# Three-scale attention: the sum with the positions writes the tokens in class order, queries and keys read them back in token order, and ScalarE's reordering copy is left out

## The chip, the cores and the metric

The kernel runs on one core of a Trainium2 chip. Times are device microseconds (us) of one launch; the figure compared is the median of several runs. A trace comes from one execution under the hardware profiler, and every row shown here is from such an execution. The engines are PE (matrix products; PEld is its loading of weights), DVE (VectorE), ACT (ScalarE) and POOL (GpSimd). Each works through its own list of instructions in the order written and waits at semaphores for the others.

## The reference, cut to what matters

The network is a chain of six parts over 256 images of 49 tokens and 128 channels: window attention, a convolutional attention, a token attention, an expert layer, the three-scale attention and a second expert layer. The change is in the three-scale attention alone:

```
def _L3_attn_ref(x, Wq, bq, Wk, bk, Wv, bv):
    x = x + _positional_encoding(s, d)[None]
    q = x @ Wq + bq
    k = x @ Wk + bk
    v = x @ Wv + bv
    for sc in (1, 2, 4):
        kh, vh = k[:, ::sc], v[:, ::sc]          # by heads, 8 heads of 16
        w = softmax(qh @ kh^T * HD ** -0.5)
        outs.append(w @ vh)
    out = mean(outs)
...
t = t + _L3_attn_ref(_ln_t(t), ...)
t = t + _L3_ffn_ref(_ln_t(t), ...)
```

The keys of the scales 2 and 4 are subsets of the keys of scale 1, so one set of exponentials serves all three, if sums can be taken by the remainder of the token's number modulo 4.

## The kernel before, in words

All activations stay in one SBUF tensor X of 128 channels by 256 x 49 tokens, float32 throughout. The phase `scales_dispatch_phase` works on 32 groups of 8 images (T = 392 tokens of a group), and a group is four pairs of images. Beside the attention it normalises finished rows for the expert layer, chooses two experts for each row and scatters the rows to memory (the `Dispatch` object `d`; its tiles begin with `d_`, and the PSUM bank `scales_sorted` is its own).

There is no scheduler. Each engine has a `body(s)` written by hand, called once for each step s, with four quarters p = 0 to 3, one pair of images in each. Groups are in flight at several depths at once: in step s the layer norm is made for group s + 2 or s + 3, the scores for pairs of group s and s + 1, the turned probabilities and the values for groups s - 3 and s - 2.

The path of one group, with the lines of the profile: PE centres it (L1299, tile `scales_cen`), ACT squares it (L1648), PE takes the variance (L1308), ACT takes the logarithm (L1666) and, first in p = 0, the inverse root (L1673, `inverse`). DVE multiplies (L1459, `norm`, into `scales_xn`, 8 images of 52 places, of which 49 are used) and in p = 1 adds the positions in place (L1469, `position`). In p = 1 PE makes queries and keys from `scales_xn` (L1315 and L1324), which ACT evacuates (L1682, and four times L1691). One step later ACT copies `scales_xn` into `scales_xv` (L1657, `arrange`), where the tokens of an image stand by class: class r holds the tokens r, r + 4, r + 8 and so on, 13 places each, 52 in all. From `scales_xv` PE makes the values (L1338), two steps after that.

Each quarter also has: PE's four transposes of probabilities (L1375, `turn`), the last of which stands behind a wait for DVE to have read the scores bank; the scores (L1350); the products with the values (L1392); DVE's maximum by class (L1479) and subtraction (L1483); ACT's exponential (L1702) and its evacuation of the transposes (L1735, `turned`); POOL's multiplication of the probabilities (L1614). Once a step ACT evacuates the values (L1745, `v_out`, in p = 1, behind the evacuation of the transposes), DVE takes the statistics of the finished rows (L1024 and L1030, behind PE's L888), and POOL makes the shares of the scales (L1605, behind ACT's L1727).

Of the kernel before, what the change touches and what calls it, by code (L numbers as in the profile page):

```python
# [19 lines left out]
ALU = mybir.AluOpType  # L20
ACT = mybir.ActivationFunctionType
AX_X = mybir.AxisListType.X

C = 128
N = 49
IMAGES = 256
GI = 8
T = GI * N
# [3 lines left out]
HD = 16  # L32
# [19 lines left out]
def due(count):  # L52


    assert isinstance(count, int) or count.min_val > 0, "a wait that could be for nothing"
    return not isinstance(count, int) or count > 0
# [1117 lines left out]
def scales_dispatch_phase(nc, sh, weights, kind, e, wsplit, rows_dram):  # L1174
# [8 lines left out]
    CLASSES, PLACES = 4, 13  # L1183
    KEYS = CLASSES * PLACES
# [3 lines left out]
    with ExitStack() as ctx:  # L1188
        def sb(name, shape, dt=F32):
            return ctx.enter_context(nc.sbuf_tensor(f"scales_{name}", shape, dt))  # L1190
# [4 lines left out]
        def ps(name, shape):  # L1195
            return ctx.enter_context(nc.psum_tensor(f"scales_{name}", shape, F32))

        sem = ctx.enter_context(PhaseSemaphores(nc, "scales"))

        cps = ps("cen", [C, 512])  # L1200
        ko, sorted_ = ps("ko", [C, 512]), ps("sorted", [C, 512])
# [4 lines left out]
        ptps = ps("ptps", [C, 512])  # L1206
        ops_ = ps("ops", [C, 512])

        place = cps[:, 400:400 + N]

        w, b_in, _, _ = weights
        b_use = sb("b_use", [C, 8])
        sq, rs = sb("sq", [C, T]), sb("rs", [C, T])
        xn = [sb(f"xn{i}", [C, GI, KEYS]) for i in range(2)]
        xv = [sb(f"xv{i}", [C, GI, KEYS]) for i in range(4)]
        qt = [sb(f"qt{i}", [C, T]) for i in range(2)]
        kbd = [sb(f"kbd{i}", [C, GI, HP, N]) for i in range(2)]
# [13 lines left out]

        wready, zeroed, marked, placed = sem("weights_ready"), sem("zeroed"), sem("marked"), sem("placed")
        mean_done, sq_done, var_done, ln_done, rs_done = sem("centred"), sem("squared"), sem("variance"), sem("logvar"), sem("rstd")
        xn_done, pos_done, xv_done = sem("normed"), sem("positioned"), sem("by_class")
        q_mm, k_mm, q_done, k_done = sem("q_mm"), sem("k_mm"), sem("q_out"), sem("k_out")
        v_mm, v_done = sem("v_mm"), sem("v_out")
        s_mm, max_done, sub_done, exp_done, sum_done = sem("s_mm"), sem("maxed"), sem("shifted"), sem("exped"), sem("summed")
# [13 lines left out]
        def chunk(s, ahead):  # L1251
            c = s.g + ahead
            return c if 0 <= c < len(d.chunks) else None
# [16 lines left out]
        def by_class(t):  # L1270

            return t[:, :, 0:KEYS].rearrange("q h (r j) -> q h r j", r=CLASSES)

        def by_place(t):

            return t[:, :, 0:KEYS].rearrange("q h (j r) -> q h r j", r=CLASSES)
# [8 lines left out]
        def _(pe):  # L1285
# [24 lines left out]
            def queries(at):  # L1310
                g = at.g
                if not at.exists():
                    return
                pe.wait_ge(pos_done, g + 1)
                pe.matmul(cps[:, 0:T], w[:, 0:C], xn[at.r % 2][:, :, 0:N], start=True, stop=True).then_inc(q_mm, 1)  # L1315

            def keys(at):
                g = at.g
                if not at.exists():
                    return  # L1320
                pe.wait_ge(pos_done, g + 1)
                if due(g):
                    pe.wait_ge(k_done, g)
                pe.matmul(ko[:, 0:T], w[:, C:2 * C], xn[at.r % 2][:, :, 0:N], start=True, stop=True).then_inc(k_mm, 1)  # L1324

            def tokens(at):

                g = at.g
                if not at.exists():
                    return  # L1330
                pe.wait_ge(xv_done, g + 1)
                pe.wait_ge(ln_done, min(g + 4, NG))
                if due(g):
                    pe.wait_ge(v_done, g)
                wv = w[:, 2 * C:3 * C].rearrange("c (h r d) -> c r h d", r=2, d=HD)
                for b in range(GI):
                    for r in range(2):
                        last = pe.matmul(vps[B1 * r:B1 * r + KEYS, b, :], xv[at.r][:, b, :], wv[:, r],  # L1338
                                         start=True, stop=True, skip_group_check=True)
                last.then_inc(v_mm, 1)  # L1340
# [96 lines left out]
        def _(dve):  # L1437
# [5 lines left out]
            for t in xn:  # L1443
                dve.memset(t[:, :, N:KEYS], 0.0).then_inc(zeroed, 1)
            dve.memset(sps[0:R, :, N:KEYS], NOWHERE).then_inc(zeroed, 1)
            dve.tensor_copy(place, sh.pos[:, :]).then_inc(placed, 1)
            dve.tensor_scalar(w[:, 2 * C:3 * C], w[:, 2 * C:3 * C], 1.0 / SCALES, None, ALU.mult).then_inc(wready, 1)
            d.prepare(dve)
            dve.wait_ge(zeroed, ZEROED)
# [1 line left out]
            def norm(at):  # L1451
                g = at.g
                if not at.exists():
                    return
                dve.wait_ge(rs_done, g + 1)
                if due(g - 1):
                    dve.wait_ge(k_mm, g - 1)
                    dve.wait_ge(xv_done, g - 1)
                dve.tensor_tensor(xn[at.r % 2][:, :, 0:N], cps[:, 0:T].rearrange("c (b n) -> c b n", n=N),  # L1459
                                  rs[:, :].rearrange("c (b n) -> c b n", n=N), ALU.mult).then_inc(xn_done, 1)  # L1460

            def position(at):

                if not at.exists():
                    return
                v = xn[at.r % 2][:, :, 0:N]
                dve.wait_ge(xn_done, at.g + 1)
                dve.wait_ge(placed, 1)
                dve.tensor_tensor(v, v, place[:, None, :].to_broadcast([C, GI, N]), ALU.add).then_inc(pos_done, 1)  # L1469

            def shift(at, p, n):

# [162 lines left out]
        def _(act):  # L1635
# [11 lines left out]
                    act.wait_ge(var_done, g)  # L1647
                act.activation(sq[:, :], cps[:, 0:T], ACT.Square).then_inc(sq_done, 1)  # L1648

            def arrange(at):  # L1650

                if not at.exists():
                    return
                act.wait_ge(pos_done, at.g + 1)
                if due(at.g - 3):
                    act.wait_ge(v_mm, at.g - 3)
                act.activation(by_class(xv[at.r]), by_place(xn[at.r % 2]), ACT.Copy).then_inc(xv_done, 1)  # L1657

            def logvar(at):
                g = at.g  # L1660
                if not at.exists():
# [13 lines left out]
            def q_out(at):  # L1675
                g, j = at.g, at.r % 2
                if not at.exists():
                    return
                act.wait_ge(q_mm, g + 1)
                if due(g * PAIRS - PAIRS):  # L1680
                    act.wait_ge(s_mm, g * PAIRS - PAIRS)
                act.activation(qt[j][:, :], cps[:, 0:T], ACT.Identity, bias=b_use[:, 0:1], scale=HD ** -0.5).then_inc(q_done, 1)  # L1682

            def k_out(at, ranks):

                g, j = at.g, at.r % 2
                if not at.exists():
                    return
                act.wait_ge(k_mm, g + 1)
                for r in ranks:  # L1690
                    last = act.activation(kbd[j][:, :, r, 0:N], ko[:, 0:T].rearrange("c (b n) -> c b n", n=N), ACT.Identity,  # L1691
                                          bias=b_use[:, 4 + r:5 + r], scale=sh.kmask[:, r:r + 1])
                if HP - 1 in ranks:
                    last.then_inc(k_done, 1)
# [53 lines left out]
            def body(s):  # L1748
                c = chunk(s, -4)
                for p in range(PAIRS):  # L1750
                    if p == 0:
                        inverse(s.ahead(2))
                        k_out(s.ahead(1), (3,))
                    if p == 2:
                        q_out(s.ahead(2))
                    expo(*pair(s, p, 1))
                    if p == 1 and c is not None:
                        d.rstd(act, c)
                    if p == 2 and c is not None:
                        d.gate(act, c)  # L1760
                    turned(*pair(s, p, -9))
                    if p == 2:
                        inverses(s.ahead(-1))
                    if p == 0:
                        arrange(s.ahead(1))
                        lowered(s.ahead(-1))
                    if p == 1:
                        v_out(s.ahead(-1))
                        if c is not None:
                            act.wait_ge(d.scaled, c + 1)  # L1770
                            d.norm(act, c)
                    if p == 2:
                        square(s.ahead(3))
                        k_out(s.ahead(2), (0,))
                    if p == 3:
                        k_out(s.ahead(2), (1, 2))
                        logvar(s.ahead(3))
                        if c is not None:
                            d.names(act, c)
                            d.second(act, c)  # L1780
                        if due(s.g) and s.g % 3 == 0 and s.g // 3 <= EXPERTS:
                            d.split_high(act, s.g // 3 - 1)
# [1064 lines left out]
```

## Time and profile before

| | |
|---|---|
| median of three runs | 2124.78 us (2123.56 to 2136.17) |
| the profiled execution, its own time | 2129.76 us |
| its span in the profile | 2128.0 us |
| mean granted clock of PE | 0.916 |
| busy over the span | PE 81%, DVE 73%, ACT 67%, POOL 67% |

The busy shares are over the whole program. The phase with the change stands between about 1121 and 1660 us; its loop proper, with `scales_xn` being made once a step, runs from 1133 to 1568 us, and only rows of that stretch say what bounds it. What the time outside the span holds (1.76 us of the profiled execution) is not touched here.

### The profile page before, as it was taken

To read this page: it belongs to the slowest core of one execution; us is meant where nothing else is said; L and a number is where in the kernel's file an instruction comes from. 1 tells how busy PE (TensorE), PEld (TensorE's weight loads), DVE (VectorE), ACT (ScalarE), POOL (GpSimd) and SP (SyncE) were. 2 spreads that over 40 slices of the span, in tenths; PEclk is the share of its full clock that TensorE was granted. 3 is DMA by queue.
4 is the path that set the end of the run, shared out by engine and by line. 5 is a ranking of instruction groups with operands and counts; after the bars stand their busy time and mean duration, and the time that the engine had idled before them with its cause. 6 is when DMAs were issued, how large, how long until landed. Compare 5 with 4: busy or idle time off the path is not lost. (4 is left out here: it accounts for less than half of the span.)

```text
span 2128.0 us, 52272 instructions
## 1 busy us (share of the span) xinstructions
PE 1718.2 (81%) x16077; PEld 1191.8 (56%) x16077; DVE 1546.5 (73%) x4552; ACT 1423.0 (67%) x3231; POOL 1425.9 (67%) x1538
## 2 busy tenths in 40 slices
PE   6999999799999467777745887887775599999973
PEld 3555555588877345555532454544444477777753
DVE  5888888578887656666644888888884588888854
ACT  5777777488888445555504989899874477777750
POOL 3556556358888747777771588888878377667665
PEclk9999999699999789999956999999986799999985
DMA  6100000221111256666561111211101577777738
GB/s 117 26 0 0 0 0 1 72 70 46 46 44 48 83 161 183 176 171 182 156 246 31 37 60 60 85 63 50 54 30 39 197 234 229 235 226 227 232 118 361
DMA packets 162928, 233.72 MB, mean 110 GB/s; under 512 B 60032, under 2 KB 122741, under 8 KB 155278
## 3 DMA queue, kind: packets, MB, share of 16 engines
q1 hardware_dynamic: 134382, 170.16, 26.8%
q0 software_dynamic: 26880, 52.27, 7.3%
q10 hardware_dynamic: 1440, 8.59, 1.0%
q8 instruction: 105, 1.72, 0.4%
q14 instruction: 121, 0.99, 0.2%
HBM read 155.37 MB, written 79.23 MB: 110 GB/s over the span
## 5 line engine op out<-in xcount | busy, mean ns | idle before, releaser
L2603 POOL DMA_INDIRECT expert_out<-moe_yr,moe_to x448 | 494.4, 1104 | 246.8 <-issue 124.0
L1154 POOL DMA_INDIRECT expert_rows<-d_row,d_pos x392 | 383.9, 979 | 105.6 <-issue 92.8
L2518 ACT ACTIVATE moe_ah<-moe_hps,moe_w 128x512 f32<-128x512 f32 (+1 forms) x336 | 230.4, 686 | 203.2 <-PE moe_hps L2468 197.5
L2559 DVE TENSOR_TENSOR moe_hl<-moe_ah,moe_hh 128x512 fp32r<-128x512 f32 (+1 forms) x336 | 236.0, 702 | 94.4 <-ACT moe_hh L2523 88.5
L1375 PE MATMUL scales_ptps<-ident,scales_pr 113*128 113x113 f32 x512 | 98.6, 293 | 102.1 <-DVE scales_sc L1483 51.0
L550 POOL TENSOR_TENSOR window_pr<-window_pr,window_rc 113x392 f32<-113x392 f32 x128 | 108.9, 851 | 107.4 <-DVE window_rc L494 107.4
L2466 PE MATMUL moe_hps<-moe_xh,moe_w 128*128 128x512 f32 (+1 forms) x336 | 137.9, 410 | 36.1 <-DMA moe_w<-moe_split 29.5
L1375 PEld LDWEIGHTS scales_ptps<-ident,scales_pr 113*128 113x128 f32 x512 | 60.3, 148 | 151.9 <-POOL scales_pr L1614 64.4
L2478 PE MATMUL moe_yps<-moe_hh,moe_w 128*128 128x512 f32 (+1 forms) x336 | 143.7, 428 | 0.9 <-DVE moe_hl L2559 0.9
L538 POOL TENSOR_TENSOR window_sc<-window_sc,window_mx 113x392 f32<-113x392 f32 x128 | 107.8, 842 | 49.6 <-DVE window_mx L468 48.5
L2468 PE MATMUL moe_hps<-moe_xh,moe_w 128*128 128x512 f32 (+1 forms) x336 | 133.9, 398 | 0.0
L2467 PE MATMUL moe_hps<-moe_xl,moe_w 128*128 128x512 f32 (+1 forms) x336 | 133.7, 398 | 0.0
L2479 PE MATMUL moe_yps<-moe_hl,moe_w 128*128 128x512 f32 (+1 forms) x336 | 133.6, 398 | 0.0
L2480 PE MATMUL moe_yps<-moe_hh,moe_w 128*128 128x512 f32 (+1 forms) x336 | 133.4, 397 | 0.0
L2454 PE MATMUL moe_xps<-ident,moe_xb 128*128 128x128 f32 x448 | 72.9, 287 | 73.0 <-DMA moe_xb<-expert_rows 72.9
L657 ACT ACTIVATE window_pt<-window_ptps 128x452 f32<-128x452 f32 x128 | 69.8, 545 | 90.7 <-PE window_ptps L334 90.6
L1614 POOL TENSOR_TENSOR scales_pr<-scales_pr,scales_fac 113x416 f32<-113x416 f32 x128 | 114.2, 905 | 4.5 <-DVE scales_fac L1521 2.4
L2454 PEld LDWEIGHTS moe_xps<-ident,moe_xb 128*128 128x128 f32 x448 | 53.5, 145 | 104.6 <-DMA moe_xb<-expert_rows 96.1
L2523 ACT ACTIVATE moe_hh<-moe_ah 128x512 fp32r<-128x512 f32 (+1 forms) x168 | 106.1, 632 | 5.3
L2557 DVE CAST moe_hh<-moe_ah 128x512 fp32r<-128x512 f32 (+1 forms) x168 | 87.0, 518 | 28.3 <-ACT moe_ah L2518 28.0
L2466 PEld LDWEIGHTS moe_hps<-moe_xh,moe_w 128*128 128x128 f32 (+1 forms) x336 | 61.2, 182 | 69.0 <-DMA moe_w<-moe_split 46.5
L1735 ACT ACTIVATE scales_pt<-scales_ptps 128x452 f32<-128x452 f32 x128 | 69.6, 543 | 45.1 <-PE scales_ptps L1375 44.2
(283 smaller groups left out, 5062.3 us busy)
## 6 DMA issues: line engine op xcount, KB each, us to landing
moe_w<-moe_split SPq DMA_DIRECT2D x56, 1026.5 KB
moe_xb<-expert_rows SPq DMA_DIRECT2D x112, 264.0 KB, 3.1
moe_w<-moe_split SPq DMA_DIRECT2D x56, 449.5 KB
c_yy<-expert_out SPq DMA_DIRECT2D x28, 448.0 KB
final_yy<-expert_out SPq DMA_DIRECT2D x28, 448.0 KB
expert_out<-moe_yr,moe_to POOLq DMA_INDIRECT x448
X<-in_x SPq DMA_DIRECT2D x32, 196.0 KB, 2.8
expert_rows<-d_row,d_pos POOLq DMA_INDIRECT x392
```

The lines of the kernel that those rows point to most:

```text
L1154: pool.indirect_dma_start(out=self.rows_dram, out_offset=bass.IndirectOffsetOnAxis(ap=self.pos[j][:, i, k:k + 1], axis=0), in_=self.row[j] ...
L1375: last = pe.transpose(ptps[:, hp * R:(hp + 1) * R], pr[at.r][p][:, 2 * hp:2 * hp + 2, :].rearrange("q h k -> q (h k)"), ident[0:R, 0:R])
L2454: last = pe.transpose(xps[:, t * C:(t + 1) * C], xb[b % NX][:, t, 0:C], ident[:, :])
L2466: pe.matmul(out, ww[:, W1H + k * P:W1H + (k + 1) * P], xh[j][:, :], start=True, stop=False)
L2467: pe.matmul(out, ww[:, W1H + k * P:W1H + (k + 1) * P], xl[j][:, :], start=False, stop=False)
L2468: pe.matmul(out, ww[:, W1L + k * P:W1L + (k + 1) * P], xh[j][:, :], start=False, stop=True).then_inc(h_mm, 1)
L2478: pe.matmul(out, ww[0:P, W2H + k * C:W2H + (k + 1) * C], high, start=(k == 0), stop=False)
L2479: pe.matmul(out, ww[0:P, W2H + k * C:W2H + (k + 1) * C], low, start=False, stop=False)
L2480: pe.matmul(out, ww[0:P, W2L + k * C:W2L + (k + 1) * C], high, start=False, stop=(k == K - 1)).then_inc(y_mm, 1)
L2518: act.activation(ah[n % NH][0:P, :], hps[n % 3][0:P, :], func, bias=bias(b, k)[0:P]).then_inc(h_done, 1)
L2559: dve.tensor_tensor(hl[n % NH][0:P, :], ah[n % NH][0:P, :], hh[n % NH][0:P, :].bitcast(F32), ALU.subtract).then_inc(hl_done, 1)
L2603: pool.indirect_dma_start(out=y_dram, out_offset=bass.IndirectOffsetOnAxis(ap=to[j][:, t:t + 1], axis=0), in_=yr[j][:, t, :], in_offset=No ...
```

## The change: what it does

`position` no longer adds in place. It reads `scales_xn` and the positions in token order and writes the sum straight into `scales_xv`, class by class: successive elements go to places 13 elements (52 bytes) apart. The padding places are now summed too, so the instruction has 416 elements where it had 392, and the positions bank gets three zero places at its end. ACT's `arrange` goes. Queries and keys read `scales_xv` through a pattern that puts the tokens back in order (step 13 elements inside a token's four, then 1), with 416 columns where there were 392, into PSUM banks of which 8 x 52 columns are now used; their evacuations read 49 of each 52. `norm` waits for the sum of the group before last instead of for its keys and its copy; `position` waits for the values of a group that are four back.

```diff
+        def in_order(t):
+            return t[:, :, 0:KEYS].rearrange("q h (r j) -> q h j r", r=CLASSES)
+        def tokens_of(bank):
+            return bank[:, 0:WIDE].rearrange("c (b n) -> c b n", n=KEYS)[:, :, 0:N]
...
-                pe.matmul(cps[:, 0:T], w[:, 0:C], xn[at.r % 2][:, :, 0:N], start=True, stop=True).then_inc(q_mm, 1)
+                pe.matmul(cps[:, 0:WIDE], w[:, 0:C], in_order(xv[at.r]), start=True, stop=True).then_inc(q_mm, 1)
...
-                pe.matmul(ko[:, 0:T], w[:, C:2 * C], xn[at.r % 2][:, :, 0:N], start=True, stop=True).then_inc(k_mm, 1)
+                pe.matmul(ko[:, 0:WIDE], w[:, C:2 * C], in_order(xv[at.r]), start=True, stop=True).then_inc(k_mm, 1)
...
                 if due(g - 1):
-                    dve.wait_ge(k_mm, g - 1)
-                    dve.wait_ge(xv_done, g - 1)
+                    dve.wait_ge(pos_done, g - 1)
...
-                v = xn[at.r % 2][:, :, 0:N]
                 dve.wait_ge(xn_done, at.g + 1)
-                dve.wait_ge(placed, 1)
-                dve.tensor_tensor(v, v, place[:, None, :].to_broadcast([C, GI, N]), ALU.add).then_inc(pos_done, 1)
+                if due(at.g - 3):
+                    dve.wait_ge(v_mm, at.g - 3)
+                dve.wait_ge(placed, 2)
+                dve.tensor_tensor(in_order(xv[at.r]), xn[at.r % 2][:, :, :].rearrange("c b (j r) -> c b j r", r=CLASSES),
+                                  place[:, :].rearrange("c (j r) -> c j r", r=CLASSES)[:, None, :, :].to_broadcast([C, GI, PLACES, CLASSES]),
+                                  ALU.add).then_inc(pos_done, 1)
...
-            def arrange(at):
-
-                if not at.exists():
-                    return
-                act.wait_ge(pos_done, at.g + 1)
-                if due(at.g - 3):
-                    act.wait_ge(v_mm, at.g - 3)
-                act.activation(by_class(xv[at.r]), by_place(xn[at.r % 2]), ACT.Copy).then_inc(xv_done, 1)
...
-                act.activation(qt[j][:, :], cps[:, 0:T], ACT.Identity, bias=b_use[:, 0:1], scale=HD ** -0.5).then_inc(q_done, 1)
+                act.activation(qt[j][:, :].rearrange("c (b n) -> c b n", n=N), tokens_of(cps), ACT.Identity, bias=b_use[:, 0:1], scale=HD ** -0.5).then_inc(q_done, 1)
...
-                    last = act.activation(kbd[j][:, :, r, 0:N], ko[:, 0:T].rearrange("c (b n) -> c b n", n=N), ACT.Identity,
+                    last = act.activation(kbd[j][:, :, r, 0:N], tokens_of(ko), ACT.Identity,
...
-                        arrange(s.ahead(1))
                         lowered(s.ahead(-1))
```

ACT's list at the start of a step, from the inverse root of the layer norm to the evacuation of the values, before:

```order
L1673 ACTIVATE scales_rs<-scales_rs 128x392
L1691 ACTIVATE scales_kbd<-scales_ko,scales_b_use,kmask 128x8x49
L1702 ACTIVATE scales_pr_1<-scales_sc 113x8x52
L1735 ACTIVATE scales_pt<-scales_ptps 128x452
L1657 ACTIVATE scales_xv<-scales_xn 128x416
L1711 ACTIVATE scales_ef<-scales_low 113x256
L1702 ACTIVATE scales_pr_2<-scales_sc 113x8x52
L955 ACTIVATE d_drs<-d_mv,eps 128x3
L957 ACTIVATE d_drs<-d_drs 128x3
L1735 ACTIVATE scales_pt<-scales_ptps 128x452
L1745 ACTIVATE scales_vbd<-scales_vps 52x32x16 x2
```

and the same piece of the changed kernel, whose lines are numbered three higher:

```order
L1676 ACTIVATE scales_rs<-scales_rs 128x392
L1694 ACTIVATE scales_kbd<-scales_ko,scales_b_use,kmask 128x8x49
L1705 ACTIVATE scales_pr_1<-scales_sc 113x8x52
L1738 ACTIVATE scales_pt<-scales_ptps 128x452
L1714 ACTIVATE scales_ef<-scales_low 113x256
L1705 ACTIVATE scales_pr_2<-scales_sc 113x8x52
L955 ACTIVATE d_drs<-d_mv,eps 128x3
L957 ACTIVATE d_drs<-d_drs 128x3
L1738 ACTIVATE scales_pt<-scales_ptps 128x452
L1748 ACTIVATE scales_vbd<-scales_vps 52x32x16 x2
```

One row is gone, the copy between the first evacuation of transposes and L1711; nothing else changed places. On DVE the same stretch reads, before,

```order
L1459 TENSOR_TENSOR scales_xn<-scales_cen,scales_rs 128x8x49
L1024 BN_STATS d_dst<-scales_sorted 128x6 x3
L1030 BN_AGGR d_mv<-d_dst 128x2 x3
L1469 TENSOR_TENSOR scales_xn<-scales_xn,scales_cen 128x8x49
L1479 TENSOR_REDUCE scales_mx<-scales_sps 113x32
L1483 TENSOR_TENSOR scales_sc<-scales_sps,scales_mx 113x416
```

and now

```order
L1468 TENSOR_TENSOR scales_xn<-scales_cen,scales_rs 128x8x49
L1024 BN_STATS d_dst<-scales_sorted 128x6 x3
L1030 BN_AGGR d_mv<-d_dst 128x2 x3
L1479 TENSOR_TENSOR scales_xv<-scales_xn,scales_cen 128x8x13x4
L1491 TENSOR_REDUCE scales_mx<-scales_sps 113x32
L1495 TENSOR_TENSOR scales_sc<-scales_sps,scales_mx 113x416
```

The sum with the positions keeps its place between the statistics and the maximum; its target and its shape (13 x 4 inside an image) are others.

## Rows read from the trace of the kernel before

**Rows 1.** Windows: stretch, us, busy us (instructions) of PE PEld DVE ACT POOL, clock, DMA.

```profile
1400.00:1500.00 100.00, 77.86 (x1112) 47.77 (x1111) 85.42 (x300) 88.76 (x229) 82.77 (x98) 0.97 0.17 56
```

**Rows 2.** Who waited for whom, 1195 to 1555 us: total us, times, longest.

```profile
DVE scales_xn L1459 <- ACT scales_rs L1673: 25.0, 25, 1.9
...
ACT scales_pt L1735 <- PE scales_ptps L1375: 19.8, 27, 1.7
```

**Rows 3.** ACT in order of time, one step: start, us, instruction, idle before.

```profile
1403.55 0.52 ACT L1673 ACTIVATE scales_rs<-scales_rs 128x392 f32<-128x392 f32 x1
...
1404.54 0.54 ACT L1702 ACTIVATE scales_pr<-scales_sc 113x416 f32<-113x416 f32 x1
...
1405.40 0.97 ACT L1657 ACTIVATE scales_xv<-scales_xn 128x416 f32<-128x416 f32 x1
1406.26 0.41 ACT L1711 ACTIVATE scales_ef<-scales_low 113x256 f32<-113x256 f32 x1
...
1408.26 0.55 ACT L1735 ACTIVATE scales_pt<-scales_ptps 128x452 f32<-128x452 f32 x1 [0.72 <-PE scales_ptps L1375]
1409.19 1.20 ACT L1745 ACTIVATE scales_vbd<-scales_vps 52x512 f32<-52x512 f32 x2 [0.38 <-PE scales_ops L1392]
...
1413.67 0.48 ACT L1648 ACTIVATE scales_sq<-scales_cen 128x392 f32<-128x392 f32 x1
...
1418.40 0.54 ACT L1673 ACTIVATE scales_rs<-scales_rs 128x392 f32<-128x392 f32 x1
```

**Rows 4.** DVE in the same step, p = 0 and 1.

```profile
1404.10 0.57 DVE L1459 TENSOR_TENSOR scales_xn<-scales_cen,scales_rs 128x392 f32<-128x392 f32 x1 [0.53 <-ACT scales_rs L1673]
1405.17 0.69 DVE L1024 BATCH_NORM_STATS2 d_dst<-scales_sorted 128x6 f32<-128x128 f32 x3 [0.50 <-PE scales_sorted L888]
...
1406.13 0.53 DVE L1469 TENSOR_TENSOR scales_xn<-scales_xn,scales_cen 128x392 f32<-128x392 f32 x1
1406.58 0.58 DVE L1479 TENSOR_REDUCE scales_mx<-scales_sps 113x32 f32<-113x416 f32 x1
1407.20 0.59 DVE L1483 TENSOR_TENSOR scales_sc<-scales_sps,scales_mx 113x416 f32<-113x416 f32 x1
```

**Rows 5.** PE in the same step, p = 1 and the start of p = 2.

```profile
1407.93 0.29 PE L1375 MATMUL scales_ptps<-ident,scales_pr 113*128 113x113 f32 x1 [0.53 <-DVE scales_sc L1483]
...
1408.64 0.38 PE L1392 MATMUL scales_ops<-scales_pt,scales_vbd 128*32 128x49 f32 x16
1408.95 0.93 PE L1315 MATMUL scales_cen<-scales_xn,scales_w 128*128 128x392 f32 x2
1409.71 0.82 PE L1324 MATMUL scales_ko<-scales_xn,scales_w 128*128 128x392 f32 x2
...
1411.53 0.32 PE L1375 MATMUL scales_ptps<-ident,scales_pr 113*128 113x113 f32 x1 [0.70 <-DVE scales_sc L1483]
...
1412.26 0.93 PE L1299 MATMUL scales_cen<-X,centre_w 128*128 128x392 f32 x2
```

**Rows 6.** DVE by form, whole program: count, busy us, mean ns, idle before.

```profile
L2582 DVE TENSOR_TENSOR moe_yr<-moe_tps,moe_gate 128x512 f32<-128x512 f32 x112 | 75.9, 678 | 2.0 <-PE moe_tps L2487 2.0
...
L2724 DVE TENSOR_TENSOR final_whole<-final_xt,final_z 128x896 f32<-128x896 f32 x14 | 24.6, 1757 | 30.4 <-POOL final_z L2707 30.4
...
L1459 DVE TENSOR_TENSOR scales_xn<-scales_cen,scales_rs 128x392 f32<-128x392 f32 x32 | 18.2, 569 | 42.2 <-ACT scales_rs L1673 42.2
...
L1469 DVE TENSOR_TENSOR scales_xn<-scales_xn,scales_cen 128x392 f32<-128x392 f32 x32 | 17.2, 538 | 0.3
```

**Rows 7.** PE's weight loads by form, 2091 to 2092.3 us.

```profile
L2716 PEld LDWEIGHTS final_xt<-ident,X 128*128 128x128 f32 x7 | 0.9, 215 | 0.9 <-DVE final_whole L2724 0.9
```

**Rows 8.** Windows of that tile alone: PE, PEld and DVE busy, granted clock, DMA.

```profile
2091.00:2092.30 1.30, 1.13 (x7) 0.94 (x7) 0.91 (x1) 1.00 1.01 411
```

**Rows 9.** PE's weight loads by form, 1700 to 1900 us.

```profile
L2454 PEld LDWEIGHTS moe_xps<-ident,moe_xb 128*128 128x128 f32 x116 | 14.5, 140 | 4.0
```

**Rows 10.** Who waited for whom while the loop fills, 1130 to 1180 us.

```profile
ACT scales_qt L1682 <- PE scales_cen L1315: 8.9, 4, 3.0
```

More of the change, by code:

```diff
@@ L1207, in scales_dispatch_phase @@
         ops_ = ps("ops", [C, 512])
-        place = cps[:, 400:400 + N]
+        WIDE = GI * KEYS
+        place = cps[:, WIDE:WIDE + KEYS]
         w, b_in, _, _ = weights
@@ L1233, in scales_dispatch_phase @@
         mean_done, sq_done, var_done, ln_done, rs_done = sem("centred"), sem("squared"), sem("variance"), sem("logvar"), sem("rstd")
-        xn_done, pos_done, xv_done = sem("normed"), sem("positioned"), sem("by_class")
+        xn_done, pos_done = sem("normed"), sem("positioned")
         q_mm, k_mm, q_done, k_done = sem("q_mm"), sem("k_mm"), sem("q_out"), sem("k_out")
@@ L1330, in tokens @@
                     return
-                pe.wait_ge(xv_done, g + 1)
+                pe.wait_ge(pos_done, g + 1)
                 pe.wait_ge(ln_done, min(g + 4, NG))
@@ L1445, in _ @@
             dve.memset(sps[0:R, :, N:KEYS], NOWHERE).then_inc(zeroed, 1)
-            dve.tensor_copy(place, sh.pos[:, :]).then_inc(placed, 1)
+            dve.tensor_copy(place[:, 0:N], sh.pos[:, :]).then_inc(placed, 1)
+            dve.memset(place[:, N:KEYS], 0.0).then_inc(placed, 1)
             dve.tensor_scalar(w[:, 2 * C:3 * C], w[:, 2 * C:3 * C], 1.0 / SCALES, None, ALU.mult).then_inc(wready, 1)
```

## The prediction

> **What bounds the kernel now.** I read the windows of the loop first, then the waits, then one step in order of time on each engine. The windows make ACT the fullest engine: 88.8 us of 100, against 85.4 on DVE, 82.8 on POOL and 77.9 on PE [rows 1]. By that view alone, a copy taken off ACT is worth its whole time. The waits say otherwise. In 360 us with 25 norms DVE sits idle before every norm until ACT's inverse root is there, 25.0 us in all, and ACT sits idle before its evacuation of transposes until PE has them, 27 times, 19.8 us in all [rows 2]. Two engines that wait for each other once a step form a ring, and what counts is what lies on it.
>
> One step, from 1403.55 us, shows the ring. ACT's inverse root starts at 1403.55 and takes 0.52 [rows 3], so it ends at 1404.07. DVE then runs the norm at 1404.10, the statistics at 1405.17 (after 0.50 of waiting for PE's L888), the sum with the positions at 1406.13, the maximum at 1406.58 and the subtraction at 1407.20, which ends at 1407.79 [rows 4]. PE's last transpose of p = 1 waits for that subtraction and runs at 1407.93 [rows 5]. ACT's evacuation follows at 1408.26, after 0.72 us of idling, PE's products with the values at 1408.64, and ACT's evacuation of the values at 1409.19, after 0.38 more [rows 3, 5]. From there ACT works through its list to the next inverse root at 1418.40. So the ring has two parts: 1404.07 to 1409.19, where DVE and PE lead and ACT's own work only fills the time, and 1409.19 to 1418.94, where ACT leads. The copy stands at 1405.40, in the first part. I followed the ring through the other steps from 1186 us on: the order is the same, and ACT idles before the evacuation of p = 1 in every one of them, 1.7 us at the longest [rows 2].
>
> **What the change removes.** The copy occupies ACT from 1405.40 to 1406.26, 0.86 us a step, 27.5 us over 32 groups [rows 3]. What follows it until the wait at 1408.26 (L1711, one exponential, two small ones) starts earlier, and ACT waits longer for the same transposes. The idle time becomes 0.72 + 0.86 = 1.58 us, and the transposes come no sooner, since DVE's list up to the subtraction has no wait for anything ACT does between its inverse root and that point. The gain is therefore put at nothing. Its cover is DVE's sum, maximum and subtraction; if that cover were gone, it would be the 27.5 us. The two waits of norm that go cost nothing either: each of the 25 norms waits for ACT alone [rows 2]. The new wait of the sum, for the values of a group four back, is for products issued a step before; queued behind it would be the maximum, the subtraction, and with them PE and ACT, but it is satisfied a whole step early.
>
> **What it adds on DVE.** The sum grows from 392 to 416 elements and writes with a step of 52 bytes. On contiguous operands 392 elements take 569 ns and 512 take 678 [rows 6], 0.91 ns for each more, so the 24 elements cost 0.02 us. For the step, the nearest row is the last stage's sum, which reads contiguously and writes 896 elements with a step of 49 elements: 1757 ns [rows 6]. Contiguous, it would be 678 + 384 x 0.91 = 1027, so the step costs 730 ns, 0.81 for each element. The new sum is then 538 + 22 + 416 x 0.81 = 899 ns, 0.36 us over the 538 of now. The lower bound is 0.02 us, a step that costs nothing. The upper takes ACT's copy, which reads 416 elements at a step of 16 bytes in 0.97 us where an exponential of as many takes 0.54 [rows 3]: 1.03 ns an element, 0.45 us. I take 0.36, since that row is of the same engine and differs from a plain sum in its writes alone. Nothing hides it: the sum lies on the ring between statistics and maximum, and everything behind it (maximum, subtraction, the last transpose, ACT's evacuations) moves by the same amount. Over 32 groups it is 11.6 us, between 0.6 and 14.4. While the loop fills, the sum leads to queries for which ACT waits [rows 10], so the first groups count too.
>
> **What it adds on PE.** A product in float32 is two instructions; queries start at 1408.95 and keys at 1409.71 [rows 5], so one instruction streams 392 columns in 0.38 us, 0.97 ns a column. The 24 columns more make 4 x 0.023 = 0.09 us a step. What a step of 52 bytes costs in the streamed operand, no row here shows. The nearest is PE's own weight load, in which 128 rows at a step of 49 elements take 215 ns [rows 7] at a granted clock of 1.00 [rows 8], and contiguous ones 140 [rows 9]: 0.59 ns each. That would be 4 x 416 x 0.59 = 0.98 us a step, 1.07 with the width. From below it is nothing; from above, ACT's 1.03 ns give 1.71, 1.80 with the width.
>
> How much is covered? After the keys PE idles 0.70 us before the last transpose of p = 2 [rows 5]. If it comes later than that, the next centring comes later too. It would end at 1412.26 + 0.93 = 1413.19, and ACT squares it at 1413.67 [rows 3, 5], 0.48 us of slack; only then is ACT's part of the ring delayed. The cover is 1.18 us, so at PE's own price the queries and keys are hidden, and at 1.03 ns they would add 1.80 - 1.18 = 0.62 us a step, 17 us over the 27 steps with transposes. In the four groups of the filling, ACT waits for queries [rows 10]: two instructions at 0.27 us each make 2 us, between 0.2 and 3.6; I take 1, since half of that time looks idle enough to hide it.
>
> One rule is set against these rows. The Trainium skill (Advanced Engine Details and Errata, section SBUF Cachelines) says that SBUF works in lines of 16 bytes and that an access pattern with a new line at every element pays for it. By that rule each of the new patterns is a bad one, the sum's write and both streamed reads. [...]
>
> ACT's evacuations read runs of 49 from places of 52 now, with as many elements; I put them at no change, since the four for the keys already work in runs of 49.
>
> **The sum.** Profiled execution: 2129.8 + 11.6 + 1 = 2142.4 us. It ran 5.0 us above the median of the three runs, 2124.8, so the median goes to 2137.4; I say 2137, 0.6% slower, with bounds of its own from 2124.8 + 0.6 + 0.2 = 2126 to 2124.8 + 14.4 + 3.6 = 2143. A measurement of this kernel can hardly tell a difference under 1% (21 us) from none.
>
> **The rivals.** *ACT's list is the bound after all.* For it: the fullest engine [rows 1]. Then the 27.5 us come off whole, 2097 us, and the sum's 0.36 us hides in DVE's waiting. Against it: ACT's waits for PE in the very quarter behind the copy. The chance is 8 in 100.
>
> *Queries and keys read at a step become the bound.* They stand ahead of the transposes of p = 2, the centring and so ACT's squaring. This decides from 1.18 us a step, that is from (1.18 - 0.09) / (4 x 416) = 0.66 ns a column. At ACT's 1.03 ns it adds 17 us: 2124.8 + 11.6 + 3.6 + 17 = 2157, slower by 1.5%. For it: both engines that show such a pattern pay more than 0.66. Against it: PE's own loads pay 0.59, and PE can overlap one instruction with the next. It is the case that the rule of the skill points to. The chance is 25 in 100.
>
> *The step costs nothing on DVE.* The last stage's long sum would be slow for another reason, such as its PSUM operand over two banks. Then the ring keeps its length, 2126 us, no change. The chance is 12 in 100; the forecast keeps 55.
>
> **Chances and range.** Faster by over 1% is the first rival, 0.08. Slower by over 1% (above 2146) is most of the second, with a little of the forecast, 0.25. The rest, 0.67, is within 1%. The range goes from 2123, just under the case without a price, to 2157, the second rival at ACT's price.
>
> **What will show it.** The sum, now into the class tile, at about 0.90 us where it was 0.54; ACT's idling before the evacuation of transposes grown by about 1.2 us a step (0.86 + 0.36), and the period of the step up by about 0.36; queries and keys longer, but with PE still waiting before the last transpose of p = 2. The forecast is wrong if the sum stays under 0.6 us, if ACT squares later because the centring comes later, or if the period shrinks, which would say that ACT's list was on the path.

## The result, and the profile after

The changed kernel takes 2133.97 us (median of 19 runs, 2130.93 to 2140.23) against 2125.64 for the kernel before in the same sittings (19 runs, 2120.0 to 2136.17). The ratio is 1.0037, 95% interval 1.0026 to 1.0047: 8 us slower, less than the 12 forecast. The profiled execution has a span of 2132.3 us. Here and below a ratio leaves out single executions that ran far longer at a lower granted clock: one of `e_none` (2181 us, clock 0.79) and one of `e_write` (2275 us, clock 0.72).

The windows of the loop, as in [rows 1], show what went from ACT and what came to PE:

```profile
1400.00:1500.00 100.00, 82.06 (x1069) 44.61 (x1071) 86.89 (x289) 84.94 (x230) 81.23 (x97) 1.00 0.17 55
```

ACT falls from 88.8 to 84.9, PE rises from 77.9 to 82.1, DVE from 85.4 to 86.9. The waits, 1195 to 1555 us, as in [rows 2]:

```profile
ACT scales_pt L1738 <- PE scales_ptps L1384: 42.3, 34, 2.2
...
DVE scales_xn L1468 <- ACT scales_rs L1676: 23.9, 24, 1.9
```

ACT's waiting for transposes doubles, from 19.8 to 42.3 us. The 22.5 us more are about what the copy took (25 times 0.86 is 21.5): its time has become idle time. DVE still waits for ACT before every norm.

One step in order of time, of the same kind as the step of [rows 3 to 5]. First ACT, up to the inverse root of three steps later:

```profile
1408.01 0.55 ACT L1676 ACTIVATE scales_rs<-scales_rs 128x392 f32<-128x392 f32 x1
...
1413.05 0.55 ACT L1738 ACTIVATE scales_pt<-scales_ptps 128x452 f32<-128x452 f32 x1 [1.70 <-PE scales_ptps L1384]
1414.07 1.19 ACT L1748 ACTIVATE scales_vbd<-scales_vps 52x512 f32<-52x512 f32 x2 [0.48 <-PE scales_ops L1401]
...
1418.57 0.50 ACT L1660 ACTIVATE scales_sq<-scales_cen 128x392 f32<-128x392 f32 x1
...
1423.32 0.55 ACT L1676 ACTIVATE scales_rs<-scales_rs 128x392 f32<-128x392 f32 x1
...
1452.01 0.55 ACT L1676 ACTIVATE scales_rs<-scales_rs 128x392 f32<-128x392 f32 x1
```

then DVE:

```profile
1409.73 0.70 DVE L1024 BATCH_NORM_STATS2 d_dst<-scales_sorted 128x6 f32<-128x128 f32 x3 [0.57 <-PE scales_sorted L888]
...
1410.69 0.85 DVE L1479 TENSOR_TENSOR scales_xv<-scales_xn,scales_cen 128x416 f32<-128x416 f32 x1
1411.37 0.57 DVE L1491 TENSOR_REDUCE scales_mx<-scales_sps 113x32 f32<-113x416 f32 x1
1411.98 0.59 DVE L1495 TENSOR_TENSOR scales_sc<-scales_sps,scales_mx 113x416 f32<-113x416 f32 x1
```

and PE:

```profile
1412.72 0.29 PE L1384 MATMUL scales_ptps<-ident,scales_pr 113*128 113x113 f32 x1 [0.76 <-DVE scales_sc L1495]
...
1413.74 1.66 PE L1324 MATMUL scales_cen<-scales_xv,scales_w 128*128 128x416 f32 x2
1415.22 1.59 PE L1333 MATMUL scales_ko<-scales_xv,scales_w 128*128 128x416 f32 x2
1416.63 0.57 PE L1384 MATMUL scales_ptps<-ident,scales_pr 113*128 113x113 f32 x4
...
1417.61 0.93 PE L1308 MATMUL scales_cen<-X,centre_w 128*128 128x392 f32 x2
```

This step takes 1423.32 - 1408.01 = 15.31 us; before it took 1418.40 - 1403.55 = 14.85 [rows 3]. The 0.46 us can be followed from start to start around the ring: inverse root to sum 2.68 after 2.58, sum to subtraction 1.29 after 1.07, subtraction to ACT's evacuation 1.07 after 1.06, that to the values' evacuation 1.02 after 0.93, and from there to the next inverse root 9.25 after 9.21. The sum is half of the loss, though its duration grew by 0.32: the maximum behind it starts 0.17 us before its end. PE now waits nowhere between the keys and the centring; the 0.70 us of [rows 5] are used up.

The next two steps tell what the forecast had not seen. They take 1452.01 - 1423.32 = 28.69 us. The kernel before took, from 1418.40 [rows 3] to

```profile
1447.08 0.52 ACT L1673 ACTIVATE scales_rs<-scales_rs 128x392 f32<-128x392 f32 x1
```

28.68 us. PE's clock was 0.95 in that stretch, but the next two such steps, from 1461.92 to 1490.60 at 1.00, take 28.68 as well. The sum and the products are as long as in the step above, and there is no loss in two steps of three.

In the first of the two POOL sets the pace, and it does so through DVE. POOL splits its half of the weights there (L1016, 2.37 us, from 1462.20 before and from 1423.58 after), so its products come late. Two small instructions of DVE then take long, L1060 (0.16 to 0.17 us in the steps on either side) and L1072 (0.25 to 0.29 there). Before, in the step from 1461.92:

```profile
1467.60 0.39 DVE L1060 TENSOR_TENSOR d_gap<-d_top 128x3 f32<-128x3 f32 x1
...
1470.79 1.26 DVE L1072 TENSOR_TENSOR d_pick<-iota,d_idx 128x48 f32<-128x48 f32 x1
```

```profile
1467.02 0.91 POOL L1614 TENSOR_TENSOR scales_pr<-scales_pr,scales_fac 113x416 f32<-113x416 f32 x1
...
1471.08 0.90 POOL L1614 TENSOR_TENSOR scales_pr<-scales_pr,scales_fac 113x416 f32<-113x416 f32 x1
```

and after, in the step from 1423.32:

```profile
1428.69 0.70 DVE L1060 TENSOR_TENSOR d_gap<-d_top 128x3 f32<-128x3 f32 x1
...
1432.19 1.26 DVE L1072 TENSOR_TENSOR d_pick<-iota,d_idx 128x48 f32<-128x48 f32 x1
```

```profile
1428.42 0.91 POOL L1626 TENSOR_TENSOR scales_pr<-scales_pr,scales_fac 113x416 f32<-113x416 f32 x1
...
1432.47 0.91 POOL L1626 TENSOR_TENSOR scales_pr<-scales_pr,scales_fac 113x416 f32<-113x416 f32 x1
```

Each of the four ends 0.06 or 0.07 us behind the product of POOL that runs beside it, and at the same time from the step's inverse root in both kernels, 6.07 and 10.13 us. From the sum to the subtraction the step is 0.24 us longer (1.31 for 1.07), and at the end of L1060 that is gone. Why DVE is held is not shown, only that it ends with POOL. In the second of the two steps (13.74 us for 13.73) nothing of this is seen; there the growth goes where the values' evacuation follows the subtraction (2.02 us for 2.15) and in the rest of the step (8.37 for 8.46).

The filling does lose. The first six inverse roots start, before, between

```profile
1133.16 0.53 ACT L1673 ACTIVATE scales_rs<-scales_rs 128x392 f32<-128x392 f32 x1
...
1186.31 0.53 ACT L1673 ACTIVATE scales_rs<-scales_rs 128x392 f32<-128x392 f32 x1
```

and after, between

```profile
1131.23 0.53 ACT L1676 ACTIVATE scales_rs<-scales_rs 128x392 f32<-128x392 f32 x1
...
1188.18 0.53 ACT L1676 ACTIVATE scales_rs<-scales_rs 128x392 f32<-128x392 f32 x1
```

that is 53.15 and 56.95 us, 3.8 more. The loss goes on for three more steps. Windows over the first eight steps and over the 23 behind them, before:

```profile
1133.16:1225.71 92.55, 70.62 (x746) 36.64 (x746) 65.92 (x170) 73.48 (x166) 32.93 (x45) 0.86 0.07 24
1225.71:1565.36 339.65, 269.23 (x3749) 164.49 (x3749) 291.13 (x1013) 302.10 (x790) 277.86 (x330) 0.95 0.18 60
```

and after:

```profile
1131.23:1230.04 98.81, 76.39 (x746) 36.97 (x746) 68.05 (x170) 67.70 (x160) 32.56 (x45) 0.85 0.06 21
1230.04:1571.45 341.41, 286.63 (x3749) 158.64 (x3749) 299.70 (x1012) 284.22 (x767) 278.78 (x330) 0.98 0.18 60
```

So of the 8.0 us that lie between the first and the last inverse root, 6.3 fall into the first eight steps. In the 23 behind them the two executions differ by only 1.8 us, but not at one clock: it was 0.95 before and 0.98 after. (The two spans differ by 4.3 us, since what lies outside this stretch ran 3.7 us shorter in the execution of the changed kernel.) ACT waits 12.1 us for queries in the filling, where it waited 8.9 [rows 10]:

```profile
ACT scales_qt L1685 <- PE scales_cen L1324: 12.1, 4, 3.8
```

That is no measure of the longer reads: `e_none` below, which has neither step of 52 bytes, waits 11.8 us there. The growth comes with the copy's going.

### The profile page after: what moved, and what is told of

Same layout as the page of the kernel before. It is cut to its first block and busy times, and to the rows that moved or that the text cites. A ratio compares the mean times of both kernels' runs of the same rounds, so it can differ in the third digit from the quotient of the medians.

```text
span 2132.3 us, 52213 instructions
## 1 busy us (share of the span) xinstructions
PE 1747.5 (82%) x16077; PEld 1189.2 (56%) x16077; DVE 1557.2 (73%) x4553; ACT 1397.8 (66%) x3199; POOL 1427.6 (67%) x1538
## 5 line engine op out<-in xcount | busy, mean ns | idle before, releaser
L1384 PE MATMUL scales_ptps<-ident,scales_pr 113*128 113x113 f32 x512 | 88.8, 285 | 85.1 <-POOL scales_pr L1626 45.5
L2559 DVE CAST moe_hh<-moe_ah 128x512 fp32r<-128x512 f32 (+1 forms) x168 | 86.9, 517 | 27.1 <-ACT moe_ah L2520 26.8
```

What stands on the lines that cost most here:

```text
L1384: last = pe.transpose(ptps[:, hp * R:(hp + 1) * R], pr[at.r][p][:, 2 * hp:2 * hp + 2, :].rearrange("q h k -> q (h k)"), ident[0:R, 0:R])
```

## The experiments

The layout of waits repeats every three steps, because in every third ACT splits expert weights at the end of a step (L946, 1.07 us) and POOL does its half in the next (L1016, 2.37 us). So three steps are the unit to compare, and only stretches at a granted clock of 1.00, since in each execution PE falls to its lower level (1.2 GHz) here and there, for some us, and these places differ from run to run (in the kernel before, the three steps from 1256.06 to 1300.55 take 44.49 us at a mean of 0.92). A window over exactly three steps, from one inverse root to the third after it, gives the period as its length and the clock with it. Before and after:

```profile
1447.08:1490.60 43.52, 33.26 (x489) 20.11 (x489) 38.13 (x133) 39.72 (x105) 34.85 (x43) 1.00 0.15 53
```

```profile
1408.01:1452.01 44.00, 36.58 (x489) 20.11 (x489) 39.11 (x132) 37.09 (x101) 36.53 (x44) 1.00 0.20 65
```

The first numbers after the stretch are its length and PE's busy time: 43.52 and 44.00, so 0.48 us in three steps at the full clock, some 4 us over the steps behind the filling. With the filling that is more than the 8 us measured; the whole times hold stretches at the lower clock too, in other places of each kernel, so the two do not add up to it exactly.

Theory: the ring of the prediction, with POOL as a second pace. After its splitting POOL is late, and engines wait for its products in places that take up a longer sum, in two steps of three. Rivals: the copy's going gives time back, which hides part of the loss; or all of the loss is PE's reads.

**Each step of 52 bytes by itself.** Three kernels without the copy: neither step, the write's alone, the reads' alone.

```diff
 e_none, e_read: the sum writes xv as it stands
-dve.tensor_tensor(in_order(xv[at.r]), ...
+dve.tensor_tensor(xv[at.r][:, :, :], xn[at.r % 2][:, :, :], place[:, None, :].to_broadcast([C, GI, KEYS]), ALU.add)
 e_none, e_write: queries and keys read xv as it stands
-pe.matmul(cps[:, 0:WIDE], w[:, 0:C], in_order(xv[at.r]), ...
+pe.matmul(cps[:, 0:WIDE], w[:, 0:C], xv[at.r][:, :, :], ...
```

> The changed kernel with both steps of 52 bytes taken out: the sum writes contiguously, queries and keys read contiguously; ScalarE's copy stays away. It leaves out the reordering into classes, so values stand in the wrong places. It times what the copy's going is worth alone. Ring theory (the copy stood beside the chain, in time that ScalarE idles): within 2 us of the kernel before. Rival (the copy's going gives time back, and the rest of the change eats it): 4 to 10 us faster than before; if ScalarE's list were the bound, 27 us faster.

> The changed kernel with the step of 52 bytes in the sum's write alone; queries and keys read contiguously, so they take tokens in class order. Ring theory with a late POOL (two of three steps hold waits for POOL that absorb the longer sum): 5 x 0.23 us while the loop fills and 9 x 0.23 later, about 3 us slower than before. Ring in every step: 32 x 0.23 to 32 x 0.32, 7 to 10 us. Rival (all is due to PE's reads): no change. Sum at 0.85 us in each.

> The changed kernel with the step of 52 bytes in the reads of queries and keys alone; the sum writes contiguously, so the tokens that are read stand in the wrong order. Ring theory with a late POOL: queries later by 0.72 us in the first four or five steps, 3 us, and about 0.13 us in every third step later, together 4 us slower than before. Rival (all is due to PE's reads): 8 us slower. Rival (the reads are hidden everywhere): no change. Queries and keys at 0.88 us an instruction in each, the sum at 0.55.

Measured against the kernel before: e_none 1.0011 (1.0000 to 1.0023), e_write 1.0047 (1.0026 to 1.0067), e_read 1.0022 (1.0008 to 1.0036). The sum takes 561 ns where it writes contiguously and 855 with the step; the keys' instruction 883 with the reading step. Three steps at a clock of 1.00, in the order e_none, e_write, e_read:

```profile
1405.48:1449.02 43.54, 33.48 (x489) 20.13 (x489) 38.49 (x132) 37.02 (x101) 36.53 (x44) 1.00 0.20 66
```

```profile
1393.76:1437.72 43.96, 33.48 (x489) 20.13 (x489) 39.10 (x132) 36.91 (x101) 36.49 (x44) 1.00 0.20 66
```

```profile
1454.20:1497.86 43.66, 36.73 (x489) 20.16 (x489) 38.65 (x132) 37.16 (x102) 35.19 (x42) 1.00 0.16 54
```

Without either step the copy's going is worth nothing over three steps: 43.54 against 43.52, and the kernel is no faster, so the rival that lets it give time back is out. (Step by step it is not the same: 15.04, 14.96 and 13.54 us, where the kernel before takes 14.84, 14.95 and 13.73.) The write costs 0.42 us in three steps, the reads 0.12, though they occupy PE for 36.73 - 33.48 = 3.25 us more. The 0.42 stand almost alone in one step: e_write takes 15.38, 14.97 and 13.61. In the second DVE's L1060 starts 5.16 us behind the inverse root in e_none and 5.37 in e_write, takes 0.92 and 0.72, and ends at 6.08 and 6.09: the longer sum only shortens the time for which DVE is held. So at the full clock the loss of the steady loop is mostly the write, and nearly all of PE's longer work is covered.

While the loop fills both count. The first eight steps take 92.55 us before, 93.58 in e_none and 96.22 in e_read, at mean clocks of 0.86, 0.86 and 0.87, so the reads cost 2.6 there; the changed kernel's 98.81, at 0.85, leave 2.6 for the write. (e_write's 91.39 ran at 0.91 and cannot be set beside them.)

Whole times agree with this for e_read: 5 us slower, 4 expected, and "hidden everywhere" is out. Its interval (1.7 to 7.7) stays under the 8 of the other rival. For e_write they do not: 10 us slower (5.5 to 14), where 3 were expected. By that number alone the rival "ring in every step", 7 to 10 us, would hold; its steps speak against it, since only one of three is longer. Its executions scatter from 2123.4 to 2143.9 us, and the profiled one is the shortest of all. What makes them scatter stays open.

**POOL's lateness.** Both kernels with POOL's splitting cut from 1024 to 64 columns in this phase; POOL sets both tiles of the low halves to zero once, ahead of the loop.

```diff
+n = self.e.half if self.e is MOE2 else 64
-dve.tensor_tensor(self.wl[x % 2][:, :], self.raw[x % 2][:, :], ...
+dve.tensor_tensor(self.wl[x % 2][:, 0:n], self.raw[x % 2][:, 0:n], ...
```

> The kernel before, with POOL's splitting of expert weights (L1016, 2.37 us in every third step of this phase) cut to 64 of 1024 columns; the rest of the low halves of the last layer's weights is left at zero. Theory (a late POOL makes two of three steps wait): the three steps of 43.5 us become about 42, 14 us faster than the kernel before. Rival (POOL's splitting is beside the path): within 2 us of it.

> The changed kernel with the same cut on POOL. Theory (the late POOL absorbs the longer sum in two of three steps): without it every step pays 0.23 us and more, so this one stands 12 to 13 us over the kernel before with the same cut, against 8 without the cut. Rival (the absorbing has to do with something else, or the sum's growth is simply smaller): the distance stays at 8 us or below.

Measured against the kernel before: p_before 0.9958 (0.9941 to 0.9975), p_after 1.0043 (1.0027 to 1.0059). The distance between the pair is 0.0085, 18 us, where it was 8. Three steps of p_before, then of p_after:

```profile
1398.70:1441.12 42.42, 33.23 (x489) 20.12 (x489) 37.01 (x133) 39.37 (x104) 34.46 (x44) 1.00 0.21 68
```

```profile
1408.61:1452.07 43.46, 36.39 (x489) 20.12 (x489) 37.74 (x132) 36.85 (x102) 34.51 (x44) 1.00 0.21 66
```

With the splitting cut the change costs 1.04 us in three steps instead of 0.48. The mean of 0.35 is the price that the forecast had put on every step, but that is chance: the steps take 14.94, 13.77 and 13.71 us in p_before and 15.38, 13.71 and 14.37 in p_after, so one grows by 0.44, one not at all and one by 0.66. Of the 0.66, 0.38 lie ahead of the sum, from the inverse root to the statistics (1.73 us for 1.35); PE's transposes wait 1.48 us for POOL's product there, 0.90 in p_before. In the second step DVE's L1061 and L1073 (L1060 and L1072 above) are no longer held, 0.17 and 0.31 us in p_before, 0.17 and 0.36 in p_after; it is 1.2 us shorter in both kernels, but shows no loss all the same. So with POOL's splitting gone more of the loss is seen, but not in the step that the splitting had held, and what delays the start of the third step is not shown. That POOL is late in fewer steps shows in its own waits for the shares, 26 in about 25 steps of p_before where the kernel before has 17:

```profile
POOL scales_wf L1608 <- ACT scales_wf L1730: 36.4, 26, 4.1
```

```profile
POOL scales_wf L1605 <- ACT scales_wf L1727: 25.1, 17, 3.6
```

The distance of 18 us is above the 12 to 13 expected. Seven and a half times 1.04 for the 23 later steps and 5.9 in the first eight (98.67 for 92.82) are 14; the loop of p_after had a mean granted clock of 0.95 against 0.98 for p_before (1195 to 1555 us), which may be the rest. p_before gained 9 us where 14 were expected.

**The sum off the ring.** DVE's sum behind the subtraction of p = 1, from the fourth group on.

```diff
-if p == 1:
+if p == 1 and s.g < 3:
     position(s.ahead(2))
 ...
 shift(*pair(s, p, 2))
+if p == 1 and s.g >= 3:
+    position(s.ahead(2))
```

> The kernel before, with DVE's sum with the positions moved behind the maximum and subtraction of p = 1, off the ring, from the fourth group on. Ring theory with a late POOL: 0.45 us less in each third step, 4 us faster than before. Ring in every step: 12 us faster. Rival (the sum was not on the ring): no change.

> The changed kernel with the same move. Ring theory with a late POOL: 0.68 us less in each third step, 6 us faster than the changed kernel, about 2 us slower than the one before. Ring in every step: 18 us faster than the changed kernel, 10 faster than the one before. Rival (PE's reads are the cost): no better than the changed kernel, 8 us slower than before.

Measured: m_before 1.0012 (0.9996 to 1.0028), no gain, a miss; m_after 1.0012 (0.9994 to 1.0030), 0.0025 or 5 us better than the changed kernel's 1.0037, where 6 were expected. Three steps of m_after take 43.22 in this stretch, and 43.0 in the stretches at 1.00 between 1243 and 1358 us, 0.8 to 1.0 less than the 44.00 of the changed kernel:

```profile
1357.51:1400.73 43.22, 37.57 (x490) 20.34 (x490) 38.97 (x133) 37.73 (x101) 36.57 (x44) 1.00 0.20 67
```

The sum with a step is thus on the ring and can be moved off it. In m_before no three steps in a row of the steady loop kept the full clock; its loop had a mean of 0.91 where the kernel before had 0.95. Single steps separate the two things: at 1.00 its first step of three takes 14.67 us for 14.84 and its third 13.72 for 13.73, so the move gains 0.17 and not 0.45, and the second, at 0.80, takes 16.30 for the 14.95 that it needs at 1.00. The clock hides a gain that was smaller than expected; why it fell there is open.

**The free time used.** ACT's splitting moved from the end of a step into the stretch where the copy stood, and POOL's half one step later.

```diff
-if due(s.g) and s.g % 3 == 0 and s.g // 3 <= EXPERTS:        # p == 3
-    d.split_high(act, s.g // 3 - 1)
+if due(s.g - 1) and s.g % 3 == 1 and s.g // 3 <= EXPERTS:    # p == 0
+    d.split_high(act, s.g // 3 - 1)
```

> The kernel before, with ScalarE's splitting of expert weights (L946, 1.07 us in every third step) moved from the end of a step, where ScalarE leads, to the stretch of p = 0 where the copy stands, and POOL's half of it one step later. With the copy there the stretch has 0.1 to 0.7 us of room, so about half of the 1.07 us is saved: 3 to 6 us faster than before. If POOL alone sets the pace of three steps: no change.

> The changed kernel with the same move, into the time that the copy left free (idle 1.2 to 1.7 us). All of the 1.07 us is saved in every third step: 9 us faster than the changed kernel, level with the one before. If POOL alone sets the pace of three steps: as slow as the changed kernel, 8 us over the one before.

Measured: w_before 1.0007 (0.9996 to 1.0018), no gain where 3 to 6 us were expected, and its three steps at 1.00 take 43.83 us (1236.13 to 1279.96) for 43.52; w_after 1.0010 (0.9997 to 1.0023), 6 us better than the changed kernel, of the 9 expected. But its three steps are as long as those of the changed kernel:

```profile
1314.89:1358.82 43.93, 36.76 (x491) 20.15 (x490) 39.55 (x133) 37.22 (x101) 36.51 (x44) 1.00 0.20 66
```

So moving the splitting, with POOL's 2.37 us still on POOL, does not shorten three steps in either kernel; where the 6 us come from is not shown.

**All three moves.** POOL's half goes to DVE in two halves, ahead of the norm, with ACT's splitting and the sum moved as above.

```diff
+if p == 0 and s.g >= 5 and s.g % 3 != 1 and (s.g + 1) // 3 - 2 < EXPERTS:
+    d.split_low_half(dve, (s.g + 1) // 3 - 2, 0 if s.g % 3 == 2 else 1)
 if p == 0:
     norm(s.ahead(2))
```

> The kernel before with three moves: ScalarE's splitting into the stretch of p = 0, POOL's splitting given to DVE in two halves just ahead of the norm, where DVE waits for ScalarE, and the sum with the positions behind the subtraction of p = 1. Theory: POOL is no longer late, the ring is 0.45 us shorter; 15 us faster than the kernel before. Rival (DVE becomes the bound, since each half takes 0.6 us ahead of the norm): no gain.

> The changed kernel with the same three moves. Theory: the free time of ScalarE is used for the splitting and the longer sum is off the ring, so 20 us faster than the kernel before and some 5 us faster than the kernel before with the same moves. Rival (PE's longer reads or DVE's longer sum count once the waits for POOL are gone): slower than the kernel before with the same moves.

Measured: best_before 0.9957 (0.9942 to 0.9972), 2117.72 us; best_after 0.9942 (0.9928 to 0.9956), 2114.94 us. Both beat both kernels, by less than expected (9 and 12 us for 15 and 20). Three steps of best_before, then of best_after:

```profile
1395.97:1438.10 42.13, 33.18 (x489) 20.05 (x489) 39.03 (x136) 39.58 (x104) 34.54 (x42) 1.00 0.21 69
```

```profile
1396.51:1438.34 41.83, 37.41 (x489) 20.34 (x489) 39.71 (x136) 37.69 (x101) 34.74 (x44) 1.00 0.21 69
```

With POOL relieved and the sum off the ring, the version without the copy has the shorter three steps, 0.30 us here; the stretches of its steady loop at 1.00 take 41.80 to 41.87, those of best_before 41.98 to 42.39. In whole times the two differ by 0.0015, as much as each interval reaches to either side, so that the freed ACT time is worth something here is likely, not settled.

## Why the prediction was right or wrong, point by point

**The copy is worth nothing: held, more narrowly than it was read.** The idle time before ACT's evacuation took over its 0.86 us (0.72 to 1.70 in the steps shown), and e_none, without copy and without steps, has the period of three steps of the kernel before. But the 0.72 us of room are those of one step in three. In the next two ACT's list ends only 0.10 us (1465.96 to 1466.06) and 0.14 us (1480.91 to 1481.05) before the evacuation starts; that is all the room that the copy left there.

**The sum with a step: right in kind, too large in both factors.** The instruction takes 854 ns, 899 forecast. But the step "everything behind it moves by the same amount" failed. The maximum overlaps the sum's end, so the ring grows by 0.22 us for 0.32 of duration. And "over 32 groups" was wrong: in one step of three DVE is held until POOL's late product ends, and the growth is gone there; in another it is taken up without POOL, by room that the forecast did not look for. The term of 11.6 us was 0.42 in three steps at the full clock, 3 us over 23 steps, and about 2.6 in the first eight. I had seen POOL near 83% and had not asked which steps it paces; the row that tells is its waits for ACT, 17 in 25 steps, which says that in the other eight POOL comes late to its work. Eight is also the number of its splittings in that stretch.

**Queries and keys: the wrong row for the price, and a cover that held better than reckoned.** Start to start, queries take 1415.22 - 1413.74 = 1.48 us for two instructions of 416 columns, 1.78 ns a column, 0.81 over the 0.97 of before. That is nearer to DVE's write (0.81 in the forecast, 0.70 measured) than to PE's own weight loads (0.59). The Trainium skill (Advanced Engine Details and Errata, section SBUF Cachelines) says that accesses which each go to another line of SBUF pay a penalty. The trace agrees with it: 0.81 ns a column for the streamed read, beside 0.70 an element for DVE's write and 1.03 for ACT's read [rows 3]. The pair grew by 1.46 us a step, from the start of queries to the transposes behind keys (2.89 for 1.43), over the cover of 1.18, and e_read lost only 0.12 in three steps. It was the cover that was sized too small. The centring ends 4.80 us after the start of queries (1413.74 to 1418.54), where it took 4.24 [rows 5]: the pause behind the keys took up 0.90 us and not 0.70, and of the 0.56 left 0.48 are the squaring's slack. ACT squares 4.50 us after the start of the values' evacuation, 4.48 before [rows 3], and 4.63 in e_read. So the sign "with PE still waiting" for the last transpose of p = 2 failed, but the sign of being wrong, a later squaring, did not come either. The slower rival, which needed 0.66 ns a column to begin, got its price and still did not come.

**The filling: the term too small.** 1 us for queries and 8 x 0.36 for the sum were forecast for the first eight steps, 3.9; the two executions differ by 6.3. The term that was mis-sized is that of the reads, 2.6 by e_read against e_none, where 2 us had been reckoned at PE's own price and half of them taken to be hidden. The wait of ACT for queries, from which it was reckoned, grows without any longer read.

**Sum.** 2137 was forecast and 2134 measured. That they lie so near is partly luck: two errors cancelled in part, the loop term, 8.6 us for 24 steps of which under 4 came, and the filling term, 2.4 us too small. The prediction also thought that this kernel could hardly tell less than 1% from none; 19 runs of each tell 0.4%.

## What to carry to other kernels

Work that an engine does while it would wait anyway is free, however full that engine is, and moving it to the engine that leads is a loss. Before a growth on a ring is multiplied by the number of steps, look which engine is late in which step: a second pace every few steps can take up small growths, and part of them can show again when it is relieved. Read the steps one by one: a mean over three can hit a forecast by chance. Look at the filling by itself. Compare periods of the whole pattern at one granted clock; whole times of a few us difference carry the clock's scatter.

## What the runs showed of the hardware

A step of 52 bytes in float32 costs DVE's write and PE's streamed read about the same for an element: the sum 561 to 854 ns for 416 elements, 0.70 each, and each of a product's two instructions 0.81 a column, 1.78 ns where it had 0.97. ACT's read at a step of 16 bytes costs more, 1.03 [rows 3]. The longer reads on PE are seen with a higher granted clock in the same stretch, 0.98 where the kernel before had 0.95 (1195 to 1555 us); but e_read has them too and stood at 0.95, and e_write has them not and stood at 0.99, so the two are not tied here.

In the step in which POOL is late, a comparison of 128 x 48 elements on DVE (L1072) takes 1.26 us where it takes 0.25 to 0.29 in the steps on either side, and ends 0.07 us behind POOL's multiplication of 113 x 416 that runs beside it, in both kernels. DVE counts as busy all that time, so that no row of waits shows it.
